# Target attention: key loads two value tiles further ahead, and weights placed in the middle of a round

**Profile.** One profiled execution on the slowest core, in us unless ns is written; L12 is line 12 of the kernel. 1 busy time (PEld: TensorE's weight loads), 2 busy tenths in 40 slices (PEclk: granted clock), 3 DMA queues, 4 the chain that ended last, 5 costly groups with the idle time before them and its releaser, 6 DMA issues.

```text
span 509.5 us, 15472 instructions
## 1 busy us (share of the span) xinstructions
PE 235.7 (46%) x6749; PEld 209.5 (41%) x6749; DVE 394.4 (77%) x128; ACT 79.5 (16%) x296; POOL 308.5 (61%) x99
## 2 busy tenths in 40 slices
PE   2115455546453453554336453463554436506357
PEld 1105345445342443443235442453444335405356
DVE  1988698977887777887777887777987777887944
ACT  1031020202102030110202102030110202003021
POOL 1609649493956838486483956838587483953910
PEclk9965758567777777757776675767657676557788
DMA  9999999999999999999999999999999999999992
GB/s 355 416 432 432 418 425 423 433 421 428 431 443 420 424 426 429 431 438 430 420 426 430 430 432 437 424 421 430 429 432 434 433 418 427 422 405 417 426 424 115
DMA packets 17429, 212.52 MB, mean 417 GB/s; under 512 B 4080, under 2 KB 4240, under 8 KB 5264
## 3 DMA queue, kind: packets, MB, share of 16 engines
q1 hardware_dynamic: 14912, 211.77, 97.8%
q10 hardware_dynamic: 2512, 0.69, 0.6%
HBM read 211.93 MB, written 0.52 MB: 417 GB/s over the span
## 4 chain that ended last, share of the span: by engine, by line
DMA 50%; DVE 35%; POOL 5%; issue 4%; PE 3%; ACT 1%; SPq 1%; DVEq 0%; POOLq 0%
DMA key<-in_r_item_keys 50%; DVE dots L272 20%; DVE key L267 14%; POOL key L200 3%; PE cross L491 2%; POOL spread L210 2%; PE placed_ps L476 1%; SPq L151 0%; ACT exps_sb L343 0%; DVE spread L303 0%; PE mixed_ps L500 0%; DVE scores L278 0%; PE out_ps L506 0%; PE query L445 0%; SPq L133 0%
## 5 line engine op out<-in xcount | busy, mean ns | idle before, releaser
L200 POOL TENSOR_TENSOR key<-key,query_sb 128x1920 f32<-128x1920 f32 x32 | 136.5, 4266 | 169.2 <-DMA key<-in_r_item_keys 150.7
L491 PE MATMUL cross<-value,spread 128*32 128x64 f32 x6400 | 150.4, 273 | 181.2 <-issue 93.3
L267 DVE TENSOR_TENSOR key<-key,query 128x4480 f32<-128x4480 f32 x32 | 154.2, 4819 | 94.5 <-DMA key<-in_r_item_keys 82.4
L491 PEld LDWEIGHTS cross<-value,spread 128*32 128x32 f32 x6400 | 141.5, 146 | 193.2 <-issue 181.8
L272 DVE TENSOR_REDUCE dots<-key 128x100 f32<-128x6400 f32 x32 | 218.2, 6820 | 3.3 <-POOL key L200 2.3
L210 POOL TENSOR_TENSOR spread<-weights,own 128x1600 f32<-128x1600 f32 x60 | 171.8, 2884 | 7.9 <-ACT weights L354 7.9
L476 PE MATMUL placed_ps<-exps_sb,place 128*128 128x200 f32 x128 | 45.8, 535 | 55.0 <-ACT exps_sb L343 54.8
L361 ACT COPY crossed<-cross 128x64 f32<-128x64 f32 x64 | 13.6, 213 | 304.8 <-PE cross L491 304.7
L476 PEld LDWEIGHTS placed_ps<-exps_sb,place 128*128 128x128 f32 x128 | 37.5, 310 | 57.3 <-ACT exps_sb L343 56.9
L343 ACT ACTIVATE exps_sb<-scores,shift 32x200 f32<-32x200 f32 x64 | 29.4, 459 | 33.1 <-DVE shift L281 31.9
L500 PE MATMUL mixed_ps<-fold,crossed 128*64 128x32 f32 x128 | 21.3, 252 | 3.4 <-ACT crossed L361 2.4
(11 more groups left out here) (31 smaller groups left out, 36.3 us busy)
## 6 DMA issues: line engine op xcount, KB each, us to landing
value<-in_r_item_values SPq DMA_DIRECT2D x63, 1600.0 KB, 21.9
key<-in_r_item_keys SPq DMA_DIRECT2D x31, 3200.0 KB, 18.7
key<-in_r_item_keys SPq DMA_DIRECT2D x4, 800.0 KB, 7.0
mask_raw<-in_r_mask SPq DMA_DIRECT2D x1, 1600.0 KB, 19.6
value<-in_r_item_values SPq DMA_DIRECT2D x1, 768.0 KB, 11.6
out<-out_sb ACTq DMA_DIRECT2D x16, 32.0 KB, 10.7
value<-in_r_item_values SPq DMA_DIRECT2D x1, 512.0 KB, 12.2
target_sb<-in_r_target_key SPq DMA_DIRECT2D x1, 384.0 KB, 19.5
```

Of the source, the lines that this page charges most:

```text
L200: nc.gpsimd.tensor_tensor(key_sb[c][:, 0:PI, :], key_sb[c][:, 0:PI, :], query_sb[:, :].unsqueeze(1).to_broadcast([P, PI, D]), ALU.mult).th ...
L267: nc.vector.tensor_tensor(key_sb[c][:, PI:, :], key_sb[c][:, PI:, :], query[:, 0:D].unsqueeze(1).to_broadcast([P, CI - PI, D]), ALU.mult). ...
L491: last = nc.tensor.matmul(cross[t % 2][q:q + TB, 0:D], spread[:, t, i, :], value_sb[t][:, i * D:(i + 1) * D], start=(i < COLS), stop=(i >= ...
```

**Old kernel.**

- time, median of 3 runs: 510.67 us (508.17 to 511.41)
- the profiled execution: 511.66 us, span 509.5 us
- DMA: 212.52 MB, mean 417 GB/s over the span
- queue of the large loads (q1): 97.8% of 16 engines' span
- VectorE (DVE) busy: 394.4 us, 77%
- GpSimd (POOL) busy: 308.5 us, 61%
- TensorE (PE) busy: 235.7 us, 46%
- VectorE's product of one key chunk (line 267): 4819 ns
- VectorE's sum of one key chunk (line 272): 6820 ns
- GpSimd's product of one key chunk (line 200): 4266 ns
- SyncE waited for VectorE's sums (line 133): 382.6 us in 30 waits

**Reference program.**

```python
q = target_key @ W_target.T
k = jnp.einsum('bld,ed->ble', item_keys, W_item)
v = jnp.einsum('bld,ed->ble', item_values, W_value)
scores = jnp.einsum('bd,bld->bl', q, k) / scaler
scores = scores + -100000000.0 * (1.0 - mask.astype(scores.dtype))
w = jax.nn.softmax(scores, axis=1)
return jnp.einsum('bl,bld->bd', w, v)
```

**Modification.** The order of the loads is shifted: a key chunk now stands two value tiles earlier against the values. Round 1's second chunk and round 2's first are asked for ahead of the loop, so at the start the two chunks of round 1 follow each other, and those of round 2 as well; after that key chunks and pairs of value tiles alternate up to the last round, whose second key chunk is followed by the eight last value tiles. TensorE makes the query of round r + 2 and places the weights of round r + 1 between the second and the third value tile of round r, and not at the round's start; in the last round this places weights of a round that doesn't exist. ScalarE's order follows: the exponentials, the copied weights and the mask of the next round come between its second and third tile. VectorE takes the reciprocal of the sums behind the scores of the next round. GpSimd's last round is now like the others.

```diff
--- before.py
+++ after.py
@@ -154,28 +154,22 @@
             sp.dma_start(mask_raw[:, :, :], mask_v).then_inc(mask_in, 16)
             sp.dma_start(wv_sb[:, :], w_value).then_inc(wv_in, 16)
             sp.dma_start(target_sb[:, HEAD:, :], target_v[:, HEAD:, :]).then_inc(target_rest_in, 16)
+
             load_values(0, 0, True)
             load_values(0, 1, True)
             load_keys(1, 0, False)
+            load_keys(1, 1, False)
             load_values(0, 2, True)
             load_values(0, 3, True)
-            load_keys(1, 1, False)
-            with sp.Fori(1, ROUNDS - 3) as r:
-                load_keys(r + 1, 0, False)
+            load_keys(2, 0, False)
+            with sp.Fori(1, ROUNDS - 2) as r:
+                load_keys(r + 1, 1, False)
                 load_values(r, 0, False)
                 load_values(r, 1, False)
-                load_keys(r + 1, 1, False)
+                load_keys(r + 2, 0, False)
                 load_values(r, 2, False)
                 load_values(r, 3, False)
-
             last = ROUNDS - 1
-            load_keys(last - 1, 0, False)
-            load_values(last - 2, 0, False)
-            load_values(last - 2, 1, False)
-            load_keys(last - 1, 1, False)
-            load_keys(last, 0, False)
-            load_values(last - 2, 2, False)
-            load_values(last - 2, 3, False)
             load_keys(last, 1, False)
             for t in range(RT):
                 load_values(last - 1, t, False)
@@ -226,15 +220,9 @@
             multiply(0, 1)
             pool.wait_ge(own_ready, 1)
             body(0, True)
-            with pool.Fori(1, ROUNDS - 2) as r:
+            with pool.Fori(1, ROUNDS - 1) as r:
                 body(r, False)
 
-            pool.wait_ge(keys_in[0], 16 * (ROUNDS - 1))
-            multiply(ROUNDS - 1, 0)
-            pool.wait_ge(keys_in[1], 16 * ROUNDS)
-            multiply(ROUNDS - 1, 1)
-            for t in range(RT):
-                spread_weights(ROUNDS - 2, t, False)
 
         @block.vector
         def _(dve):
@@ -289,11 +277,11 @@
             with dve.Fori(1, ROUNDS) as r:
                 dve.wait_ge(keys_in[0], 16 * r)
                 chunk(r, 0)
-
-                invert(r - 1)
                 dve.wait_ge(keys_in[1], 16 * (r + 1))
                 chunk(r, 1)
                 softmax(r)
+
+                invert(r - 1)
 
             nc.vector.memset(credit[:, 0:1], 0.0).then_inc(multiplied, CHUNKS)
             invert(ROUNDS - 1)
@@ -379,25 +367,22 @@
                     return mask_raw[:, r, :]
                 return mask_raw[:, bass.ds(r, 1), :].rearrange("p r x -> p (r x)")
 
-            def body(r, first, left, early):
+            def body(r, first, left):
                 evacuate(r, 0, first)
                 if left == 2:
                     stage_target(r + 2, target_t[:, bass.ds((r + 2) * P, P)], False)
                 evacuate(r, 1, first)
-                evacuate(r, 2, first)
                 if left == 2:
                     copy_query(r + 2, False)
-                if early:
+                if left:
                     exps(r + 1, False)
-                evacuate(r, 3, first)
-                copy_mixed(r)
-                if left and not early:
-                    exps(r + 1, False)
-                store_out(r, first)
-                if left:
                     copy_weights(r + 1, False)
                 if left == 2:
                     cast_mask(r + 2, raw_mask(r + 2), False)
+                evacuate(r, 2, first)
+                evacuate(r, 3, first)
+                copy_mixed(r)
+                store_out(r, first)
 
             act.wait_ge(folded, 1)
             nc.scalar.copy(w_query[:, :], mixed_ps[0:D, 0:D]).then_inc(folded_copied, 1)
@@ -418,15 +403,14 @@
             exps(0, True)
             copy_weights(0, True)
             cast_mask(1, raw_mask(1), False)
-            body(0, True, 2, False)
-            with act.Fori(1, ROUNDS - 3) as r:
-                body(r, False, 2, False)
-
-            body(ROUNDS - 3, False, 2, True)
+            body(0, True, 2)
+            with act.Fori(1, ROUNDS - 2) as r:
+                body(r, False, 2)
 
             act.sem_inc(target_staged, 2)
-            body(ROUNDS - 2, False, 1, True)
-            body(ROUNDS - 1, False, 0, False)
+            body(ROUNDS - 2, False, 1)
+            act.sem_inc(exps_ready, RT)
+            body(ROUNDS - 1, False, 0)
             act.wait_ge(out_stored, 16 * ROUNDS)
 
         @block.tensor
@@ -505,16 +489,17 @@
                 pe.wait_ge(mixed_copied, r + 2)
                 nc.tensor.matmul(out_ps[:, 0:D], mixed[:, :], wv_t[:, :], start=True, stop=True).then_inc(out_ready, 1)
 
+            place_weights(0)
             with pe.Fori(0, ROUNDS) as r:
-                place_weights(r)
                 cross_products(r, 0)
                 cross_products(r, 1)
                 pick(r, 0)
+
+                pe.wait_ge(multiplied, CHUNKS * (r + 2))
+                make_query(r + 2)
+                place_weights(r + 1)
                 cross_products(r, 2)
                 pick(r, 1)
-
-                pe.wait_ge(multiplied, CHUNKS * (r + 2))
-                make_query(r + 2)
                 cross_products(r, 3)
                 pick(r, 2)
                 pick(r, 3)
```

**Estimate beforehand.** The transfers were taken to bound the kernel, so only its ends could pay: plus 3 us at the head, minus 1.4 at the tail's hole, minus about 3.5 behind the last byte, about 2 less: 508.7 us, between 505 and 512.

**After the run.** The kernel now needs 0.98% more time.

The changed kernel takes 515.53 us (median of 6 runs, 514.68 to 516.20) against 510.84 us for the one before: 1.0098 of it, with a 95% interval of 1.0074 to 1.0122. It is slower by about 1%. Its profiled execution took 514.99 us with a span of 512.8 us (before 511.66 and 509.5), so the two traces show 3.3 us of the 4.7 us between the medians.

The account below looks back on a forecast made before the run.

Parts of the forecast that it names:

- Transfers bound the middle, and it stays: Steady loop: 16 DMA engines always busy at 429 GB/s, 30.6 us a round against about 24 us of VectorE work; unchanged.
- A hole of about 3 us where the two key chunks of round 2 follow each other: Head: VectorE frees round 1's second chunk near 63.4, queue empty near 62.3, new transfer needs about 2 us; plus 3 us.
- The old hole at the tail, 1.4 us, goes: Tail: the old order's own hole, 391 against 429 GB/s over 15 us, disappears; minus 1.4 us.
- The query comes in time, and the last weights are ready near 490.8 us: Round 15: VectorE no longer waits for a late query, so the weights are ready about 4 us earlier, near 490.8.
- The spreads end near 498 and the products follow the loads: Round 15: spreading the weights takes 7.0 us, ending near 498, then the products keep up with the value loads.
- About 3.5 us less behind the last byte: End of kernel: less time remains behind the last transferred bytes, products ending near 504; minus about 3.5 us.
- The idle placement costs 1.6 to 3 us: Last round on TensorE: a useless placement for a round 16 stands ahead of the last two tiles, 1.6 to 3 us.
- The strongest way to the other side: Head hole of 5 to 6 us from bandwidth lost before the queue empties, idle placement eating the remaining gain: 512 us.

**Why the prediction was wrong.**

The prediction was about 2 us faster, 508.7 us, between 505 and 512. The kernel became 4.7 us slower, 515.53 us, or 0.98%.

**The main cause** of the slowdown is a hole in the transfers at the start, 3.8 us long, which costs 2.5 us net of an old hole of 1.4 us that is gone. With it comes a wait of VectorE at the end, 5.5 us long, which ate what the change should have won there. In the two traces the span grew by 3.3 us: 2.5 up to the last key chunk and 0.8 behind it.

The runs bear on both. With one sum of round 1 cut short, which closes the hole, and GpSimd kept from colliding with VectorE's scaling of the scores, a collision that this cut brings about, the last key chunk was taken up 3.4 us sooner and the ratio to the kernel before fell from 1.0098 to 1.0046. With VectorE's last reciprocal moved behind the spreads, and nothing else, it fell to 1.0059. With the shortened sum and the moved reciprocal together, but without the guard against the collision, it fell to 1.0009 (0.9984 to 1.0034), no measurable difference from the kernel before. The two effects do not simply add. The shortened sum alone gave nothing (1.0103, with the collision in nearly every round), so beside it the moved reciprocal was worth 0.9 points and not 0.4. The interval of the moved reciprocal (1.0034 to 1.0083) overlaps that of the changed kernel (1.0074 to 1.0122). So both causes are on the path, but their shares of the 1% are known only roughly. The shortened sum with both the guard and the moved reciprocal was not run.

- *Transfers bound the middle, and it stays.* Right. 429 GB/s in both kernels over the same 62 us.
- *A hole of about 3 us where the two key chunks of round 2 follow each other.* The mechanism was right, the size was too small: it measured 3.8 us. VectorE released the chunk at 63.3 us as computed. But the queue was empty at 61.1 us and not at 62.3, and up to then it ran at full rate (435 GB/s from 60 to 61). For a new transfer to get going it counted 2 us. The new load was issued at 63.49, its first bytes moved about 0.8 us later, and the rate was 243 GB/s from 64 to 66, which costs another 0.9 us. A wait put into the kernel before opened a hole that cost 13.0 us more than the same stretch did before, and its span rose by 12.8 us: there a hole was paid in full.
- *The old hole at the tail, 1.4 us, goes.* Right: 391 GB/s became 434. Net of both holes the last key chunk is taken up 2.5 us later.
- *The query comes in time, and the last weights are ready near 490.8 us.* Nearly right: 491.35, against 494.99 before.
- *The spreads end near 498 and the products follow the loads.* This is the step that failed. The spreads began at 496.85, 5.5 us behind their weights, and ended at 503.9. Ahead of them in VectorE's order stands the reciprocal of round 15, which may not overwrite the value that round 14's output still needs. That output comes behind the last placement and two more tiles on TensorE, and so at 496.64. In the kernel before the same reciprocal was through at 492.29, ahead of the weights at 494.99, and cost nothing. I let weights release the spreads and didn't look at what else stood in front of them. With the reciprocal moved behind the spreads these began at 491.55 and the span fell by 2.7 us, and not by 5.5, because TensorE itself stood in the way next: it began the products of round 15 at 497.72, behind the last two tiles and the output of round 14. So the products would not have followed the loads even without the wait.
- *About 3.5 us less behind the last byte.* This gain, the product of that step, did not come. The last bytes landed near 503.3 against 500.3 before (near 502 was expected), and the kernel ended 9.5 us behind them, against 9.2 before. The forecast's own figures give 3.2 us for this term: 9.0 behind the last byte (509.5 - 500.5), then 5.8 (507.8 - 502).
- *The idle placement costs 1.6 to 3 us.* In the changed kernel's chain of waits it takes 1.55 us between the second and third tile of round 15. No run confirms that it would come off: the attempt to leave it out made TensorE's last round into separate code, and the kernel took 519.58 us.
- *The strongest way to the other side*, 512 us. It named the right hole, but for 5 to 6 us and by a loss of bandwidth before the queue is empty, which the trace doesn't show. The reciprocal's wait was not in it. That wait is not all that lies beyond the range: with the reciprocal moved the ratio of 1.0059 still stands for 513.9 us, against the 510.84 of the kernel before.

The last value loads were held up too, because the last two tiles of round 14 come behind the last placement on TensorE: the last tile's were issued at 494.94, and the rate fell to 205 GB/s for 2 us, 1.0 us lost. The last two tiles of products started at 505.62, about 2 us behind the end of the transfers, so this did not set the end.

The new wait also puts TensorE's clock on the path. In the changed kernel's trace the first tile behind the last placement took 2.12 us; in the kernel with the shortened sum and the guard it took 2.99 at a granted clock of 0.50, and of the 3.4 us won up to the placement 1.8 were left when the spreads began.

**What to carry to other kernels.**

In a kernel bound by its transfers, reckon each change of the load order at the start and at the end. Where two loads follow each other that wait on the same slow engine, the bytes queued ahead of the second must take longer to move than the engine needs to free its buffer; if they don't, the queue runs dry, and that time comes back only if something else was going to hold the transfers up later. When work moves to another place in an engine's order, list everything that each waiting engine has queued in front of its critical instruction, and which value that item must not overwrite. A last round that differs from the loop only by work left out can cost more than the work, if it has to be written out as code of its own.

**What the runs showed of the hardware.**

- VectorE's scaling of the scores reads two tiles in SBUF (128 x 200). It took 0.37 us alone, and 4.4 us when it started 0.02 us behind a GpSimd product of 4.2 us; it ended 0.2 us after that product. VectorE's own product of keys, with the keys in SBUF and the query in PSUM, took 4.82 us with or without GpSimd's product beside it. By the Trainium skill, "SBUF — State Buffer", section "Who interferes with whom", a VectorE instruction with two inputs in SBUF contends with a GpSimd instruction that reads SBUF, the one that issues first blocks the other for its whole length, and a VectorE instruction with at most one input in SBUF does not contend, outside of certain fast modes. The trace agrees in both cases. In this kernel the collision can come back round after round: with the second key chunk of round 1 freed 5.5 us sooner, the instruction took 3.68 us in the mean of 16 rounds.
- A last round written out behind TensorE's loop raised the instruction queue's transfers from 3 to 6 and stopped TensorE for 2.2 us, and for 3.75 us in a second kernel with the same last round.
- A queue of large loads ran at 435 GB/s up to its end and then stood empty; the next load, issued at 63.49, moved its first bytes about 0.8 us later, and over the 2 us from 64 to 66 the rate was 243 GB/s.
